# Mixer and mixture-of-experts layer: rows scattered to slot order ahead of the experts, results added into one sum in DRAM

## What was changed

- In the shared stage each row tile is extended from 256 to 288 columns: the row, its 16 combine weights, its row number, and padding. It is scattered to slot order in `rows_d` by four indirect DMAs (64 in all) on GpSimd. Slots without a row hold zeros and a row number of a spare tile; 16 stores during the mixer write them first. The rows of the shared stage pass through four buffers and are loaded by SyncE.
- Which expert owns which tile is computed by VectorE in 7 wide operations.
- In the expert stage SyncE loads slot tiles as contiguous blocks into eight buffers, GpSimd copies the row numbers to an index, VectorE multiplies by the weight in its gating step, and GpSimd scatters the result with addition into `acc_d`, which the shared stage has filled with `res`. Each such scatter is issued after the one before it has landed.
- Two PSUM banks each serve the turned rows, the turned hidden values and the results, where one did.
- The end is 16 copies from `acc_d` to the output in DRAM.

```diff
+            def clear(i):
+                if i < XT // CLEAR:
+                    sp.dma_start(rows_t[:, i * CLEAR:(i + 1) * CLEAR, :],
+                                 pad_row[:, :].unsqueeze(1).to_broadcast([P, CLEAR, XW])).then_inc(pads_stored, 16)
...
+            def store_res(q):
+                sp.wait_ge(s_added, q + 1)
+                sp.dma_start(acc_d[0][q * P:(q + 1) * P, :], res[:, q, :]).then_inc(acc_ready, 16)
...
+            def load_rows(k, j):
+                s = j % XR
+                sp.dma_start(row_slot(j), rows_d.rearrange("(t p) c -> t p c", p=P)[k]).then_inc(gathered[s], 16)
...
             for i in range(2):
                 sp.wait_ge(scattered[i], 16 * XT // 2)
-            for q in range(NT):
-                sp.dma_start(yl[:, q, :], y_v[q]).then_inc(y_in[q], 16)
-            for q in range(NT):
-                sp.wait_ge(sum_made, q + 1)
-                sp.dma_start(out_v[q // BATCH, q % BATCH], res[:, q, :]).then_inc(out_stored[q % 2], 16)
+            for g in range(GROUPS):
+                for b in range(BATCH):
+                    sp.dma_start(out[b, g * P:(g + 1) * P, :], acc_v[g * BATCH + b]).then_inc(out_stored[b % 2], 16)
...
-            for i in range(NT * TOPK):
-                pool.indirect_dma_start(out=table_d, out_offset=bass.IndirectOffsetOnAxis(ap=slot_i[:, i:i + 1], axis=0),
-                                        in_=pair[:, i:i + 1], in_offset=None).then_inc(table_written, 16)
+            for k in range(NT):
+                s = k % XG
+                pool.wait_ge(rows_in[s], 16 * (k // XG + 1))
+                nc.gpsimd.tensor_copy(xg[:, s, D:D + E + 1], meta[:, k, :]).then_inc(meta_put, 1)
+                pool.wait_ge(meta_put, k + 1)
+                for j in range(TOPK):
+                    i = k * TOPK + j
+                    pool.indirect_dma_start(out=rows_d, out_offset=bass.IndirectOffsetOnAxis(ap=slot_i[:, i:i + 1], axis=0),
+                                            in_=xg[:, s, :], in_offset=None).then_inc(rows_placed[s], 16)
...
-            for k in range(XT + 2):
+            for k in range(XT):
                 if k + XG < XT:
-                    gather(k + XG)
-                if k >= 2:
-                    pool.wait_ge(e_y_made, k - 1)
-                    pool.indirect_dma_start(out=y_d, out_offset=bass.IndirectOffsetOnAxis(ap=tab[:, k - 2:k - 1], axis=0),
-                                            in_=y_sb[:, k % 2, :], in_offset=None).then_inc(scattered[k % 2], 16)
+                    index(k + XG)
+                pool.wait_ge(e_y_made, k + 1)
+                pool.wait_ge(index_made, k + 1)
+                if k >= 1:
+                    pool.wait_ge(scattered[(k - 1) % 2], 16 * ((k + 1) // 2))
+                pool.indirect_dma_start(out=acc_d[0], out_offset=bass.IndirectOffsetOnAxis(ap=idx_i[:, k % XR:k % XR + 1], axis=0),
+                                        in_=y_sb[:, k % 2, :], in_offset=None, compute_op=ALU.add).then_inc(scattered[k % 2], 16)
...
-                nc.vector.tensor_tensor(act_h[:, par * EI:(par + 1) * EI], act_s[:, 0:EI], bank[1 + par][:, EI:2 * EI], ALU.mult).then_inc(e_gated_made, 1)
+                nc.vector.scalar_tensor_tensor(out=act_h[:, par * EI:(par + 1) * EI], in0=act_s[:, 0:EI],
+                                               scalar=row_slot(j)[:, bass.ds(D + e, 1)], in1=bank[1 + par][:, EI:2 * EI],
+                                               op0=ALU.mult, op1=ALU.mult).then_inc(e_gated_made, 1)
...
-                nc.scalar.copy(y_sb[:, par, :], bank[7][:, 0:D]).then_inc(e_y_made, 1)
+                nc.scalar.copy(y_sb[:, par, :], bank[6 + par][:, 0:D]).then_inc(e_y_made, 1)
```

More of the change, by code:

```diff
@@ L51 @@
 XT = 80
-ROWS = T * TOPK
 ER = 17
+XW = D + 32
+XR = 8
+PADS = T
+AR = T + P
 WU = K2 * 2 * EI
@@ L236, in build @@
         so = sb("so", [P, NT, TOPK, E], F32, rt)
+        wo = sb("wo", [P, NT * TOPK, E], F32, rt)
         slf = sb("slf", [P, NT * TOPK], F32, rt)
-        si = sb("si", [P, NT * TOPK], I32, rt)
-        s_hi7 = sb("s_hi7", [P, NT * TOPK], I32, rt)
-        s_lo7 = sb("s_lo7", [P, NT * TOPK], I32, rt)
+        tge = sb("tge", [1, XT + XG, E], F32, rt)
+        tpk = sb("tpk", [1, XT // XG, XG + 2], F32, rt)
         rt.close()
-        fin = ExitStack()
-        yl = sb("yl", [P, NT, TOPK * D], F32, fin)
-        fin.close()
         pl = ExitStack()
@@ L270, in build, with row_slot @@
         stage_d = y_sb[:, :, :].rearrange("p a d -> p (a d)")
-        table_d = nc.dram_tensor("table_dram", (P * XT, 1), I32, kind="Internal").ap()
-        y_d = nc.dram_tensor("y_dram", (ROWS + P * XT, D), F32, kind="Internal").ap()
-        out_v = out.rearrange("b (g p) d -> g b p d", p=P)
+        xg_b = stage_w[:, 0, 0:XG * XW].rearrange("p (s c) -> p s c", c=XW)
+        def row_slot(j):
+            s = j % XR
+            return xg[:, s, :] if s < XG else xg_b[:, s - XG, :]
+        rows_d = nc.dram_tensor("rows_dram", (XT * P, XW), F32, kind="Internal").ap()
+        acc_d = [nc.dram_tensor(f"acc_dram{i}", (AR, D), F32, kind="Internal").ap() for i in range(1)]
+        out_v = out.rearrange("b (g p) d -> g p b d", p=P)
         xdt_d = nc.dram_tensor("xdt_dram", (NT, P, D), F32, kind="Internal").ap()
@@ L358, in build @@
         rconsts_in = sem("rconsts_in")
-        pairs_made = sem("pairs_made")
-        table_cleared = sem("table_cleared")
+        tokens_made = sem("tokens_made")
+        pads_made = sem("pads_made")
+        pads_stored = sem("pads_stored")
+        acc_zeroed = sem("acc_zeroed")
+        acc_ready = sem("acc_ready")
+        combine_made = sem("combine_made")
+        meta_put = sem("meta_put")
+        rows_placed = [sem(f"rows_placed{i}") for i in range(XG)]
         routing_steps = sem("routing_steps")
@@ L376, in build @@
         unit_lo_made = sem("unit_lo_made")
-        rows_in = [sem("rows_in0"), sem("rows_in1")]
+        rows_in = [sem(f"rows_in{i}") for i in range(XG)]
         s_x_turned = sem("s_x_turned")
@@ L389, in build @@
         s_added = sem("s_added")
-        gathered = [sem(f"gathered{i}") for i in range(XG)]
+        gathered = [sem(f"gathered{i}") for i in range(XR)]
+        index_made = sem("index_made")
         e_x_turned = sem("e_x_turned")
@@ L403, in build @@
         scattered = [sem("scattered0"), sem("scattered1")]
-        y_in = [sem(f"y_in{q}") for q in range(NT)]
-        sum_made = sem("sum_made")
         pad_zeroed = sem("pad_zeroed")
-        tile_steps = sem("tile_steps")
         def rconst(name):
@@ L437, in expert_tiles, with tile_experts, read, now @@
         def expert_tiles(eng, step):
-            rounds = (XT - 2) // XG
-            for k in range(1, XG + 2):
-                step(k, k // XG, k % XG)
+            rounds = (XT - 2) // XR
+            for j in range(1, XR + 2):
+                step(j, 0, j)
             with eng.Fori(1, rounds) as i:
[L443 to L446, removed]
+                for j in range(2, XR + 2):
+                    step(i * XR + j, i, j)
+            for j in range(2, XT - rounds * XR):
+                step(rounds * XR + j, rounds, j)
+        def tile_experts(eng):
+            regs = [eng.alloc_register("packed0"), eng.alloc_register("packed1")]
+            def read(n):
+                for h in range(2):
+                    at = n * 2 + h
+                    eng.reg_load(regs[h], epack[0:1, at:at + 1] if isinstance(at, int) else epack[0:1, bass.ds(at, 1)])
+            def now():
+                lo, hi = (eng.snap(r) for r in regs)
+                return [lo // E ** j % E for j in range(XG)] + [hi // E ** j % E for j in range(XG + 2)]
+            return read, now
         def split3(out_ap, pairs):
@@ L464, in build @@
         EARLY = 4
+        CLEAR = 5
         SPLIT = NT - 3
@@ L495, in _ @@
             sp.dma_start(rcst[:, :], rcst_in).then_inc(rconsts_in, 16)
-            sp.wait_ge(pairs_made, 2)
-            sp.dma_start(table_d.rearrange("(p t) o -> p (t o)", t=XT), init[:, :]).then_inc(table_cleared, 16)
+            sp.wait_ge(pads_made, 3)
+            rows_t = rows_d.rearrange("(t p) c -> p t c", p=P)
+            acc_t = [a.rearrange("(t p) d -> p t d", p=P) for a in acc_d]
+            def clear(i):
+                if i < XT // CLEAR:
+                    sp.dma_start(rows_t[:, i * CLEAR:(i + 1) * CLEAR, :],
+                                 pad_row[:, :].unsqueeze(1).to_broadcast([P, CLEAR, XW])).then_inc(pads_stored, 16)
+                elif i == XT // CLEAR:
+                    sp.dma_start(acc_t[0][:, NT, :], pad_row[:, 0:D]).then_inc(acc_zeroed, 16)
             for step in range(-PAIRS, NT + 5):
+                clear(step + PAIRS)
                 u = step + PAIRS
@@ L539, in _, with next_rows @@
             load_unit(1, 1)
[L540 to L544, removed]
+            for i in range(2):
+                sp.wait_ge(xn2_stored[i], 16 * NT // 2)
+            shared_rows(sp, 2, 2)
+            shared_rows(sp, 3, 3)
```

(178 more changed lines are left out.)

81 lines of the change are left out of this document (39 added, 42 removed).

## The computation

```python
x = x + mixer(layernorm(x))                  # 4 x 512 x 256
h = layernorm(x).reshape(-1, 256)            # T = 2048 rows
probs = softmax(h @ gate_w.T)                # E = 16 experts
topk_w, topk_idx = top_k(probs, 4)
topk_w = topk_w / topk_w.sum(-1, keepdims=True)
combine = (one_hot(topk_idx, 16) * topk_w[..., None]).sum(1)
shared = silu_mul(h @ shared_gate_up.T, 704) @ shared_down.T
shared = shared * sigmoid(h @ shared_gate_vec.T)
for w_gu, w_d, cw in experts:                # inner width 176
    acc = acc + (silu_mul(h @ w_gu.T, 176) @ w_d.T) * cw[:, None]
return x + shared + acc
```

## Where the time went without the edit

| what | us |
|---|---|
| time, median of 3 runs | 590.44 |
| span of the profiled execution | 592.5 |
| PE busy (share of the span) | 466.6 (79%) |
| DVE busy | 378.9 (64%) |
| ACT busy | 261.6 (44%) |
| POOL busy | 367.5 (62%) |
| L639, POOL: one indirect DMA into the table (64 of them) | 1.070 |
| L669, POOL: one gather (80) | 0.971 |
| L681, POOL: one scatter (80) | 0.989 |
| chain that ended last: POOL, DVE, issue, PE | 40%, 20%, 15%, 7% |

### One profiled run, no edit

How to read it: one execution, slowest core, us unless ns; L and a number is a source line. 1 busy time by engine, 2 the same in 40 slices (tenths; PEclk the granted TensorE clock), 3 DMA queues, 4 the chain that set the end, 5 groups by cost and what they waited for, 6 DMA issues and landing times.

```text
span 592.5 us, 13116 instructions
## 1 busy us (share of the span) xinstructions
PE 466.6 (79%) x3996; PEld 394.7 (67%) x3997; DVE 378.9 (64%) x892; ACT 261.6 (44%) x804; POOL 367.5 (62%) x382
## 2 busy tenths in 40 slices
PE   0788767977869577999999759999999999999400
PEld 0667534645546366999999748888888888888300
DVE  5966798999999888566665534344434443444198
ACT  2489981323225242454443425455444545455200
POOL 3345699768553302777777856777777777777300
PEclk9999886779689679999999869999999999999755
DMA  7011111011511040333442122333333333323396
GB/s 239 1 37 37 38 49 25 20 34 40 197 28 46 20 138 18 103 103 102 112 134 90 50 63 81 106 101 102 100 104 105 98 101 102 106 97 106 126 410 218
DMA packets 37348, 56.15 MB, mean 95 GB/s; under 512 B 16192, under 2 KB 27072, under 8 KB 37312
## 3 DMA queue, kind: packets, MB, share of 16 engines
q1 hardware_dynamic: 24448, 32.15, 16.1%
q0 software_dynamic: 9728, 21.02, 11.2%
q10 hardware_dynamic: 3136, 2.53, 1.5%
HBM read 38.82 MB, written 16.85 MB: 94 GB/s over the span
## 4 chain that ended last, share of the span: by engine, by line
POOL 40%; DVE 20%; issue 15%; PE 7%; DMA 2%; ACT 1%; SPq 0%; POOLq 0%; DVEq 0%; ACTq 0%
POOL y_dram L681 12%; POOL xg L669 12%; POOL table_dram L639 12%; DVE res L1267 4%; DVE mm L1031 4%; PE bank L454 3%; DVE tmp_s L1017 2%; POOL em L654 1%; DVE rsb L952 1%; DVE yab L950 1%; DMA yl<-y_dram 1%; POOL ef L655 1%; DVE t L1038 1%; DMA xg<-xn_dram,tok 1%; PE bank L1367 1%
## 5 line engine op out<-in xcount | busy, mean ns | idle before, releaser
L454 PE MATMUL bank<-wu,th_hi 88*128 (+2 forms) x672 | 161.8, 311 | 9.9 <-DVE th_lo L1185 5.9
L454 PEld LDWEIGHTS bank<-wu,th_hi 88*128 88x128 f32 (+1 forms) x672 | 115.6, 193 | 17.9 <-issue 8.7
L454 PE MATMUL bank<-wu,tx_hi 128*128 128x352 f32 (+1 forms) x416 | 115.2, 338 | 3.5 <-DVE th_lo L1243 1.6
L639 POOL DMA_INDIRECT table_dram<-pair,slot_i x64 | 68.5, 1070 | 54.6 <-DVE slot_i L1172 35.4
L454 PE MATMUL bank<-wu,th_lo 88*128 (+2 forms) x336 | 99.6, 296 | 0.0
L681 POOL DMA_INDIRECT y_dram<-y_sb,tab x80 | 79.1, 989 | 31.7 <-issue 22.3
L1237 DVE TENSOR_TENSOR act_h<-act_s,bank 128x176 f32<-128x176 f32 x80 | 27.1, 338 | 107.9 <-ACT act_s L906 79.8
L669 POOL DMA_INDIRECT xg<-xn_dram,tok x80 | 77.7, 971 | 25.4 <-issue 24.4
L454 PEld LDWEIGHTS bank<-wu,tx_hi 128*128 128x128 f32 x416 | 75.9, 193 | 7.7 <-issue 6.8
L454 PE MATMUL bank<-wu,tx_lo 128*128 128x352 f32 (+1 forms) x208 | 68.1, 327 | 0.0
L454 PEld LDWEIGHTS bank<-wu,th_lo 88*128 88x128 f32 (+1 forms) x336 | 64.8, 193 | 0.0
(11 more groups left out here) (184 smaller groups left out, 977.0 us busy)
## 6 DMA issues: line engine op xcount, KB each, us to landing
stage_w<-in_w_units SPq DMA_DIRECT2D x14, 608.0 KB
yl<-y_dram SPq DMA_DIRECT2D x16, 512.0 KB, 10.1
res<-in_x SPq DMA_DIRECT2D x4, 512.0 KB, 9.3
xdt_dram<-xdt SPq DMA_DIRECT2D x8, 256.0 KB, 2.2
xb<-xdt_dram SPq DMA_DIRECT2D x64, 32.0 KB, 1.8
xn_dram<-xn SPq DMA_DIRECT2D x16, 128.0 KB, 1.7
out<-res SPq DMA_DIRECT2D x16, 128.0 KB, 6.7
raw<-in_w_units SPq DMA_DIRECT2D x3, 608.0 KB, 4.8
```

Source lines behind the costliest of these rows:

```text
L454: last = nc.tensor.matmul(out_ap, a, b, start=(i == 0), stop=(i == n - 1))
L639: pool.indirect_dma_start(out=table_d, out_offset=bass.IndirectOffsetOnAxis(ap=slot_i[:, i:i + 1], axis=0), in_=pair[:, i:i + 1], in_offse ...
```

## Forecast, written ahead of the run

It took GpSimd's queue as the bound, with a chain of scatter landings replacing its gather. Sum: 590.4 + 54 (chain) - 6 (handover) - 20 (tail) + 2 (padding stores) = 620 us, range 575 to 672; slower given 0.67.

## Measured

The edit cost 25.8% of the run time.

The changed kernel took 745.6 us (median of 4 runs, 741.66 to 747.4) beside 592.43 us for the kernel before in the same comparison: a ratio of 1.258, 95% interval 1.250 to 1.267. It is slower by about 153 us, not by the 30 us forecast, and lies outside the range given (575 to 672 us). The profiled execution has a span of 744.1 us.

A forecast was written before the change was run, and what follows sets the result against it.

The forecast's parts named there:

- the chain of landings: Expert stage: each adding scatter must land before the next is issued, replacing the gather as GpSimd's bound; 54 us more.
- the shorter tail: End of kernel: about 33 us of loads and additions become a 2 MB DRAM copy of about 12 us; 20 us less.
- the length of one round trip: Expert stage: scatter, read, add and write take 3.2 us a tile, 2.6 to 4.2 possible, against 2.52 us before.
- the loads hide under the chain: Expert stage: loads, like VectorE's weighting and TensorE, all hide under the 3.2 us scatter chain; no time added.
- the way to the faster side: Expert stage: destination read hides in the transfer, 2.6 us a tile, ending at 572 us; faster by over 1% given 0.27.
- The handover: Before the expert stage: GpSimd's tile arithmetic and first-gather wait, 320.75 to 343.68 us, go to VectorE; 6 us less.
- padding stores: First stage: 11.8 MB of stores share a queue with its small loads; 2 us more.

## Afterwards

### Why the prediction was wrong

**The main cause of the measured outcome.** Each adding scatter waits until the one before has landed in DRAM, and one such round trip takes 4.70 us where a tile took 2.52 us before. Over 80 tiles the expert stage grew from 201.3 to 374.9 us. With only the wait for the scatter just before taken away, by two sums in turn, and the addition kept, the kernel took 559.8 us instead of 745.6 us, below the 588.7 us of the kernel before beside it. (That kernel leaves the second sum out of the output.)

**The mechanism and the direction were forecast right.** The prediction said that GpSimd would lose its gather but that the chain of landings would take its place as the bound, that the addition would lengthen each landing, and that this would outweigh the shorter tail. Four kernels show each part, with the scatters one behind the other or in turn into two sums, and with the addition or plain. Serial and plain, the kernel took 644.0 us; serial and adding, 745.6 us; two in turn and plain, 547.3 us; two in turn and adding, 559.8 us. The two costs do not simply add: the addition costs 101.6 us where landings stand one behind the other, and 12.5 us where a second scatter may be in flight. The wait costs 185.8 us with the addition and 96.7 us without.

**The step that failed is the length of one round trip.** It was estimated at 3.2 us a tile for scatter, read, add and write, with at most 4.2 us possible; it measured 4.70 us. The term was forecast as 80 x 0.68 = 54 us and came out as 173.6 us. Two pieces were too small:
- The landing of the adding scatter takes 3.9 us from the start of its instruction, where about 3.1 us was reckoned. The estimate took the plain scatter's 2.44 us and added a read. But the addition also holds GpSimd's instruction for 1.56 us instead of the 0.99 us of the plain scatter before, and the rest of the landing grew from 2.44 - 0.99 = 1.45 us to 3.9 - 1.56 = 2.3 us. In it the same bytes go in 96 packets more. With rows of half the width and as many packets the landing was still 3.3 us.
- From a landing to the next start 0.76 us go by, where about 0.1 us was reckoned (the plain landing of 2.44 us "with the wake-up" was taken as the old period of 2.57 us). The old trace shows only the 0.30 us between two transfers on GpSimd that waited for no landing. With the landing waited for ahead of GpSimd's other waits, the gap fell to 0.27 us, but the median landing rose to 4.4 us and the tile only fell to 4.55 us. The rise came with the loads of slot tiles, which then started 1.2 us behind a scatter's start instead of 0.7 us. Behind the last load the landing was 3.6 us and the tile 3.91 us. That the loads cause it was not tried in a run.

That the loads hide under the chain was also too simple. A plain scatter in the serial chain lands after a median of 2.7 us, but after 2.4 us, as in the old trace, once no load runs beside it:

```profile
617.50 2.40 DMA acc_dram<-y_sb,idx_i
...
620.68 2.41 DMA acc_dram<-y_sb,idx_i
```

The serial plain kernel came to 3.47 us a tile over the stage and to 3.18 us in these last tiles. Neither is the old period. Even the way to the faster side that the prediction named, an addition that hides in the transfer, would thus not have ended at 572 us but near the 644.0 us of the kernel without the addition.

On the plain transfer, the Trainium skill, page "DMA: Bandwidth & Descriptors", section "Anatomy of one DMA — SWDGE (gpsimd) path", gives a fixed cost of about 2.0 us plus the bytes at 436 GB/s. By that figure 131 KB land in an estimated 2.3 us. The trace agrees for the plain scatter before, 2.44 us; for the adding scatter it shows 3.9 us, and the measurement decides.

**The tail was forecast right.** From the last landing to the end 34.1 us became 12.7 us, 21.4 us less against 20 forecast. Sixteen DRAM copies of 128 KB start within 10.07 us.

**The handover gave almost nothing.** Some 23 us of GpSimd's tile arithmetic and waiting ahead of the first gather fell away, and 6 us less 2 us of padding stores were forecast as gain; the first result scatter came only 0.6 us earlier. TensorE, which had been busy for 16.5 of the 23 us between 321 and 344 us, was busy for 21.1 us of them and became the one that was waited for. The last low part of the shared stage on VectorE shows it, before and after:

```profile
L1183 DVE TENSOR_TENSOR th_lo<-bank,th_hi x16: 677/684/692, 232.0 to 334.8; 128x512 fp32r<-128x512 f32 x16
```

```profile
L1235 DVE TENSOR_TENSOR th_lo<-bank,th_hi x16: 677/685/692, 237.7 to 343.0; 128x512 fp32r<-128x512 f32 x16
```

It moved from 334.8 to 343.0 us. Of these 8.2 us, 3.4 us were there when the shared stage began (its first matmuls at 220.26 instead of 216.83 us), where 2 us had been given to the padding stores. The other 4.8 us lie beside VectorE's new work between the shared tiles, 1.2 us and 2.0 us for the combine weights and 1.5 us twice for the owners of the tiles, 6.2 us together. That these pieces cause the shift was not tried in a run.

**What was not the cause.** The lower granted clock of TensorE (0.73 in the middle of the expert stage) is a consequence: with two sums in turn it was 1.00 there again with no change to TensorE's work. The loads of the slot tiles, the weighting in VectorE's gating step and the doubled buffers do not bound: with plain scatters in turn a tile took 2.21 us, less than the 2.52 us before. What the loads do to the landing in the changed kernel is small, 3.9 us where 3.7 us is seen behind the last load.

### What to carry to other kernels

Before transfers are put one behind the other, count the whole round trip, from the start of the instruction through the landing to the next start, times their number: here 4.70 us times 80 outweighed every saving. The old trace, in which transfers overlap, gave the bare landing of a plain scatter (2.44 us, and 2.4 us in the serial chain without loads). It gave neither the restart of 0.76 us nor what the addition and the loads beside it add. When a sum in DRAM needs order, spread it over two sums so that each scatter waits only for the one before the last; here that was worth 185.8 us, but the cost of joining the two sums at the end is not in it and was not measured. In a serial chain, look as well at what other transfers start beside each link.

Where the order itself is needed, the Trainium skill, page "DMA: Bandwidth & Descriptors", section "Rules for kernel authors", says that an adding transfer reads its destination and writes it later, that another write in between is lost, and that one must wait for the earlier one's semaphore. No run here took the wait away on one and the same sum.

When a profile names as the releaser, the event that ended a wait, an instruction that was itself woken by the same event, count which tile it serves: the copy named here served the tile after.

### What the runs showed of the hardware that was not expected

- The addition lengthens GpSimd's own indirect scatter of 128 rows from 0.97 to 1.56 us, whether the row is 1 KB or 512 B wide. A small cast on GpSimd starts 0.99 us into it and takes 0.78 us there, against 0.19 us behind a plain scatter.
- The landing of an adding scatter fell only from 3.9 to 3.3 us when the rows were halved. An adding scatter of 128 rows took 96 packets more than a plain one of the same bytes.
- Adding scatters started 2.37 us apart, so that two were in flight, did not slow each other down: a median landing of 3.9 us as with one in flight, with the DMA engines' busy share at 0.67 instead of 0.34.
- A landing to the next start on GpSimd took 0.76 us in most tiles, with or without a cast in the same tile and with a plain or an adding scatter. With that wait ahead of GpSimd's two others it took 0.27 us.
- In the serial chains a scatter landed sooner once no load of a slot tile ran beside it: 2.4 us instead of a median of 2.7 us for the plain one, 3.6 us instead of 4.4 us for the adding one with the wait first.
